# Sorted expert tiles of the first half: gathered from stored tokens in place of a scatter and a reload

## The diff under test

The first half's normalised tokens are stored in token order (`token_rows`). For each token VectorE forms two one-hot rows from its sorted row: its place in the tile (128 wide) and its tile, the latter times the token's batch offset and times its partition. TensorE multiplies them over all batches and choices, which gives for every place and tile the number of the token that belongs there. GpSimd then gathers each sorted tile with one indirect DMA straight into SBUF. In the attention stages, two tiles are gathered at step 16, the others after GpSimd has counted the stage done; group 3's statistics on VectorE and its rstd on GpSimd also move behind that count. In the expert stages with one choice, the last group's turning, logits, routing and the second half's sort come one tile later, on VectorE the routing two tiles later. The second half keeps the scatter and the reload.

```diff
+    def invert(R):
+        bank = take(R.name, "source")
+        sem.wait_ge(K.inverted, R.indexed0 // HALVES + R.k)
+        terms = [(R.at_place[c][:, b, :], R.ids[c][:, b, :]) for c in range(R.k) for b in range(HB)]
+        filled(products(bank[:, 0:2 * R.NT], terms), R.name, "source")
...
-            if R.k == 1 and tile == 0:
+            if R.k == 1 and tile == 1:
                 tokens_turned(R, 3)
-            if R.k == 1 and tile == 1:
+            if R.k == 1 and tile == 2:
                 logits(R, 3)
-            if R.k == 1 and tile == 3:
+            if R.k == 1 and tile == 4:
                 sort_half(R, 1)
...
             if b == 15:
                 sort_half(A.then, 0)
+            if b == 16:
+                sources(A.then)
+        end()
         tokens_stats(A.then, 3)
-        end()
...
+    def one_hots(R, c):
+
+        rows = R.rows_f[c][:, 0:HB]
+        if c == 0:
+            dve.tensor_copy(R.counts, R.counts_u)
+        chained(dve.tensor_scalar(R.at_tile, rows, 1.0 / S, 0.5 - 0.5 / S, ALU.mult, ALU.subtract))
+        chained(dve.tensor_scalar(R.tile_of, R.at_tile, ROUND1, ROUND1, ALU.add, ALU.subtract))
+        dve.tensor_tensor(R.in_tile[c], R.counts[:, 0:R.NT].unsqueeze(1).broadcast_to([128, HB, R.NT]),
+                          R.tile_of.unsqueeze(2).broadcast_to([128, HB, R.NT]), ALU.is_equal)
+        chained(dve.scalar_tensor_tensor(R.place_of, R.tile_of, -float(S), rows, ALU.mult, ALU.add))
+        dve.tensor_tensor(R.ids[c][:, :, 0:R.NT], R.in_tile[c],
+                          R.counts[:, S:S + HB].unsqueeze(2).broadcast_to([128, HB, R.NT]), ALU.mult)
+        dve.tensor_tensor(R.ids[c][:, :, R.NT:2 * R.NT], R.in_tile[c],
+                          R.counts[:, S + HB:S + HB + 1].unsqueeze(2).broadcast_to([128, HB, R.NT]), ALU.mult)
+        dve.tensor_tensor(R.at_place[c], R.counts[:, 0:S].unsqueeze(1).broadcast_to([128, HB, S]),
+                          R.place_of.unsqueeze(2).broadcast_to([128, HB, S]), ALU.is_equal).then_inc(K.inverted, 1)
+
+    def sources(R):
+
+        key = (R.name, "source")
+        parts = bank_of(key)[:, 0:2 * R.NT].rearrange("p (h t) -> p t h", h=2)
+        sem.wait_ge(K.filled, K.fill[key])
+        empty(dve.tensor_reduce(R.source_f, parts, AX.X, ALU.add), key)
+        sem.wait_ge(*K.emptied_at(key))
+        dve.tensor_copy(R.source, R.source_f).then_inc(K.sources, 1)
...
+        if half == 0:
+            for c in range(R.k):
+                one_hots(R, c)
...
-            if R.k == 1 and tile == 0:
+            if R.k == 1 and tile == 2:
                 route(R, 3)
-            if R.k == 1 and tile == 2:
+            if R.k == 1 and tile == 3:
                 sort_half(R, 1)
...
-            if 16 <= b < 20:
-                scatter(A.then, 0, range(2 * (b - 16), 2 * (b - 16) + 2))
+            if b == 16:
+                sorted_tokens(A.then, range(0, 2))
             for n in K.loads_of(A.name, b):
                 split_weights(n)
+        sem.wait_ge(K.p_split, A.split0 + 2 * B)
+        pool.memset(K.ended[:, :], 0.0).then_inc(K.stage_done, stages.one())
+        sorted_tokens(A.then, range(2, 2 * GB))
         rstd(slice(0, 128), group(3))
-        end()
+        sorted_tokens(A.then, range(2 * GB, A.then.NT))
...
-            scatter(N.then, 0, range(HB))
+            pool.memset(K.ended[:, :], 0.0).then_inc(K.stage_done, stages.one())
+            sorted_tokens(N.then, range(N.then.NT))
+            return
         end()
...
+    def sorted_tokens(R, tiles):
+
+        sem.wait_ge(K.tokens_stored, 16 * (NG // HALVES) * (R.number + 1))
+        sem.wait_ge(K.sources, R.number + 1)
+        for tile in tiles:
+            n, j = R.where[tile]
+            pool.indirect_dma_start(R.rows(n)[:, j, :], None, R.token_rows,
+                                    bass.IndirectOffsetOnAxis(ap=R.source[:, tile:tile + 1], axis=0),
+                                    bounds_check=HB * S - 1, oob_is_err=False).then_inc(K.tiles_gathered[n], 16)
...
-        load_tiles(A.then, 0)
+            if b == 13:
+                store_tokens(A.then)
```

More of the change, by code:

```diff
@@ L26 @@
 ROUND0 = 2.0 ** 23
+ROUND1 = 1.5 * 2.0 ** 23
 STAGE = 640
@@ L180, in __init__ @@
         self.table_of = sb("table_of", [128, len(STAGES)], F32)
+        self.ended = sb("ended", [128, 1], F32)
         self.row_index = sb("row_index", [128, 2, B], U32)
@@ L208, in __init__ @@
         n_sorted = sorted_tiles(2)
-        self.sorted_in, self.sorted_out = (
-            [nc.dram_tensor(f"sorted_{way}{half}", [n_sorted * S, D], F32, kind="Internal").ap()
-             for half in range(HALVES)] for way in ("in", "out"))
+        self.sorted_in = nc.dram_tensor("sorted_in", [n_sorted * S, D], F32, kind="Internal").ap()
+        self.sorted_out = [nc.dram_tensor(f"sorted_out{half}", [n_sorted * S, D], F32, kind="Internal").ap()
+                           for half in range(HALVES)]
+        self.token_rows = nc.dram_tensor("token_rows", [HB * S, D], F32, kind="Internal").ap()
         self.x1_dram = nc.dram_tensor("x1_dram", [128, B * D], F32, kind="Internal").ap()
@@ L222, in __init__ @@
         self.x1_saved, self.x1_back = [sem(f"x1_saved{g}") for g in range(NG)], sem("x1_back")
-        self.scattered = [sem(f"scattered{half}") for half in range(HALVES)]
+        self.scattered, self.tokens_stored = sem("scattered"), sem("tokens_stored")
+        self.inverted, self.sources = sem("inverted"), sem("sources")
         self.tiles_loaded = [sem(f"tiles_loaded{n}") for n in range(HALVES * -(-n_sorted // GB))]
+        self.tiles_gathered = [sem(f"tiles_gathered{n}") for n in range(-(-n_sorted // GB))]
         self.results_saved = [sem(f"results_saved{half}") for half in range(HALVES)]
@@ L630, in __init__ @@
         self.half_chunks = len(self.chunks) // HALVES
-        self.rows_in = [v[0:NT * S, :] for v in K.sorted_in]
+        self.rows_in = K.sorted_in[0:NT * S, :]
         self.rows_out = [v[0:NT * S, :] for v in K.sorted_out]
-        self.in_tiles = [v.rearrange("(t p) d -> p t d", p=S) for v in self.rows_in]
+        self.in_tiles = self.rows_in.rearrange("(t p) d -> p t d", p=S)
         self.out_tiles = [v.rearrange("(t p) d -> p t d", p=S) for v in self.rows_out]
@@ L672, in __init__ @@
         self.expert_w, self.expert_b = small(HALVES * self.NT_ROW, U32), small(HALVES * self.NT_ROW, U32)
+        self.token_rows = K.token_rows
+        self.counts_u, self.counts = small(S + HB + 1, U32), small(S + HB + 1, BF16)
+        self.at_tile, self.tile_of, self.place_of = small(HB), small(HB, BF16), small(HB, BF16)
+        self.source_f, self.source = small(NT), small(NT, U32)
+        at = AREA - D - NT * D
+        self.at_place = [K.carve(at + HB * S // 2 * c, HB * S // 2, BF16).rearrange("p (b s) -> p b s", b=HB)
+                         for c in range(k)]
+        at += k * HB * S // 2
+        self.ids = [K.carve(at + HB * NT * c, HB * NT, BF16).rearrange("p (b n) -> p b n", b=HB) for c in range(k)]
+        at += k * HB * NT
+        self.in_tile = [K.carve(at + HB * NT // 2 * c, HB * NT // 2, BF16).rearrange("p (b t) -> p b t", b=HB)
+                        for c in range(k)]
+        assert at + k * HB * NT // 2 <= AREA - D
         self.w1, self.w2 = K.moe_w1, K.moe_w2
@@ L1199, in dense @@
                 sort_half(A.then, 0)
+            if b == 16:
+                invert(A.then)
         end()
@@ L1255, in feed_forward @@
                 router_hidden(N.then, r)
+            if half == 1:
+                invert(N.then)
             for r in (2 * half, 2 * half + 1):
@@ L1298, in turn_chunk @@
             bank = take(name, "tiles", n)
-            sem.wait_ge(K.tiles_loaded[n], R.chunk_loads[n])
+            loaded = K.tiles_loaded if R.chunks[n][0] else K.tiles_gathered
+            sem.wait_ge(loaded[n], R.chunk_loads[n])
             for j in range(m):
@@ L2564, in feed_forward @@
             sort_half(N.then, 0)
+            sources(N.then)
             for r in (2, 3):
@@ L2978, in prepare_sort @@
         pool.iota(R.tile_no_u[0:1, :], pattern=[[1, R.NT]], base=0, channel_multiplier=0)
+        pool.iota(R.counts_u[:, 0:S], pattern=[[1, S]], base=0, channel_multiplier=0)
+        pool.iota(R.counts_u[:, S:S + HB], pattern=[[S, HB]], base=0, channel_multiplier=0)
+        pool.iota(R.counts_u[:, S + HB:S + HB + 1], pattern=[[1, 1]], base=0, channel_multiplier=1)
         for v in R.sums[0] + R.sums[1]:
@@ L2981, in prepare_sort, with scatter @@
         ins.then_inc(K.sort_ready, 1)
-    def scatter(R, half, batches):
-        sem.wait_ge(K.rows_zeroed, 16 * HALVES)
-        sem.wait_ge(K.tokens_normed, NG * R.number + NG // HALVES * (half + 1))
+    def scatter(R):
+        sem.wait_ge(K.rows_zeroed, 16)
+        sem.wait_ge(K.tokens_normed, NG * R.number + NG)
         for c in range(R.k):
[L2988 to L2992, removed]
+            sem.wait_ge(K.indexed, R.indexed0 + R.k + c + 1)
+            for b in range(HB):
```

(30 more changed lines are left out.)

## What the kernel has to compute

```python
for each layer:
    x = x + attention(layernorm(x), ctx)
    x = x + feed_forward(layernorm(x))

# L0m, L3m: one expert a token (128 -> 512 -> 128)
expert = argmax(n @ wr + br)
out = gelu(n @ w1[expert] + b1[expert]) @ w2[expert] + b2[expert]

# L2m: two experts a token, weighted
logits = silu(n @ rw1 + rb1) @ rw2 + rb2
w = softmax over the two largest logits
out = n + sum over the two of w * (silu(n @ we1 + be1) @ we2 + be2)
```

## The kernel as it stood

| | |
|---|---|
| median of 3 runs | 1186.86 us (1181.87 to 1187.91) |
| profiled execution, its own time | 1180.25 us |
| its span | 1178.5 us |
| busy: PE, DVE, ACT, POOL | 876.0 (74%), 825.5 (70%), 709.4 (60%), 557.3 (47%) us |
| chain that ended last, by engine | PE 33%, DVE 28%, ACT 14%, issue 12%, POOL 7%, DMA 4% |
| in that chain, scatter into `sorted_in` | POOL L2990 3% |

### Its profile

The page is one execution under the profiler, slowest core; times in us unless marked ns, Lnnn a source line. Parts: engine busy times, 40 slices in busy tenths (PEclk is TensorE's granted clock), DMA queues, the critical chain, the costliest instruction groups (busy, mean ns, idle before and its releaser), DMA issues.

```text
span 1178.5 us, 35741 instructions
## 1 busy us (share of the span) xinstructions
PE 876.0 (74%) x14275; PEld 664.8 (56%) x14340; DVE 825.5 (70%) x2234; ACT 709.4 (60%) x1441; POOL 557.3 (47%) x580
## 2 busy tenths in 40 slices
PE   3687748878999665688988488989289855777683
PEld 2455547736777444255675256766278733555682
DVE  4676737878878797688877577757656848676553
ACT  4877545766655665676557467666367674764331
POOL 3474755456567245254451422222551575657334
PEclk9787859989999977799999699999689977887787
DMA  4330142131010000100001000000142221110223
GB/s 111 91 97 28 53 111 80 54 84 37 29 38 21 32 23 22 51 22 12 4 4 46 1 3 4 5 3 2 36 134 67 66 77 41 37 37 28 61 86 88
DMA packets 63040, 53.75 MB, mean 46 GB/s; under 512 B 13915, under 2 KB 51291, under 8 KB 62685
## 3 DMA queue, kind: packets, MB, share of 16 engines
q1 hardware_dynamic: 57100, 42.25, 12.5%
q0 software_dynamic: 4096, 8.40, 2.3%
q10 hardware_dynamic: 1683, 0.81, 0.3%
HBM read 34.22 MB, written 16.25 MB: 43 GB/s over the span
## 4 chain that ended last, share of the span: by engine, by line
PE 33%; DVE 28%; ACT 14%; issue 12%; POOL 7%; DMA 4%; POOLq 1%; ACTq 0%; SPq 0%; DVEq 0%
PE psum L740 12%; PE psum L1324 3%; DVE area L2039 3%; POOL sorted_in L2990 3%; DVE stats L2020 2%; PE psum L1342 2%; ACT xn L1438 2%; DVE negm L2180 2%; ACT area L1414 1%; PE psum L882 1%; DVE x L2582 1%; DVE area L2212 1%; PE psum L964 1%; PE psum L747 1%; DVE area L2363 1%
## 5 line engine op out<-in xcount | busy, mean ns | idle before, releaser
L1414 ACT ACTIVATE area<-psum 128x512 bf16<-128x512 f32 (+2 forms) x164 | 85.6, 537 | 125.5 <-PE psum L740 66.2
L2039 DVE TENSOR_TENSOR area<-psum,area 128x512 bf16<-128x512 f32 (+3 forms) x156 | 92.8, 619 | 39.4 <-ACT area L1414 38.0
L2793 POOL TENSOR_TENSOR moe<-stage,moe 128x512 bf16<-128x512 f32 x47 | 54.4, 1157 | 106.9 <-ACT moe L1409 106.9
L2693 DVE TENSOR_TENSOR area<-area 128x512 bf16<-128x512 f32 x106 | 74.0, 703 | 43.6 <-ACT area L1937 31.5
L1598 ACT ACTIVATE area<-psum 77x1024 f32<-77x1024 f32 (+1 forms) x96 | 92.7, 1016 | 18.0 <-PE psum L893 11.5
L1324 PE MATMUL psum<-xT_hi,moe 128*128 128x128 bf16 x848 | 98.4, 227 | 4.8 <-DVE xT_lo L2039 2.8
L1342 PE MATMUL psum<-moe,area 128*128 x424 | 84.3, 279 | 2.3 <-DVE area L2693 2.2
L1324 PE MATMUL psum<-xT_lo,moe 128*128 128x128 bf16 x424 | 84.4, 227 | 0.0
L2786 POOL TENSOR_SCALAR rstd<-moments 128x4 f32<-128x4 f32 (+1 forms) x49 | 13.4, 274 | 148.3 <-DVE moments L2024 145.2
L1324 PEld LDWEIGHTS psum<-xT_hi,moe 128*128 x848 | 76.4, 102 | 9.3 <-issue 6.3
L2920 POOL TENSOR_TENSOR area<-area 128x640 bf16<-128x640 f32 x64 | 79.2, 1258 | 0.0
(11 more groups left out here) (276 smaller groups left out, 3027.4 us busy)
## 6 DMA issues: line engine op xcount, KB each, us to landing
area<-sorted_in SPq DMA_DIRECT2D x22, 256.0 KB, 3.8
sorted_out<-area SPq DMA_DIRECT2D x22, 256.0 KB
stage<-in_w_L0m SPq DMA_DIRECT2D x16, 256.0 KB, 2.8
stage<-in_w_L2m SPq DMA_DIRECT2D x16, 256.0 KB, 2.8
stage<-in_w_L3m SPq DMA_DIRECT2D x16, 256.0 KB, 2.7
sorted_in<-area SPq DMA_DIRECT2D x2, 1472.0 KB, 7.4
stage<-in_w_L2a SPq DMA_DIRECT2D x8, 320.0 KB, 3.2
stage<-in_w_L1x SPq DMA_DIRECT2D x6, 320.0 KB, 3.0
```

What stands on the lines that cost most here:

```text
L1414: ins = act.activation(out, bank, ACT.Copy)
L2039: ins = dve.tensor_tensor(out, bank, high, ALU.subtract)
L2693: dve.tensor_tensor(R.HL[u], R.HF[u], upper(R.HF[u]), ALU.subtract).then_inc(K.tile_split, tiles.one())
```

## On the chip

Run time went up by 1.2%.

The changed kernel takes 1200.31 us (median of 9 runs, 1197.31 to 1203.38) against 1184.58 us before (median of 10). The ratio is 1.0124, with a 95% interval of 1.0093 to 1.0155: 15.7 us slower. The profiled execution took 1206.4 us by itself, its span is 1204.4 us; that of before took 1180.25 us. The two profiles so lie 26 us apart, further than the medians, because stretches that the change leaves alone also differ: 14.6 of the 26 us lie in them.

What follows compares the result with a forecast made beforehand. The prediction placed the effect at the three borders into expert stages: about 1 us gained in each of two one-choice stages, 0 in the two-choice stage, summing to -2 us; likeliest 1185 us, range 1174 to 1196 us.

Steps and rivals of the forecast that it cites:

- The delay by the one-hots: VectorE before the expert stages: comparison and six smaller operations take some 3 us per choice; TensorE's attention ends about 3 us later.
- The start of the one-choice stages: L0m and L3m: of 6.5 us from last first-half scatter to TensorE's start on sorted tiles, 2 to 3 us are kept.
- The second half is what a one-choice stage ends by: L0m and L3m: second-half tiles follow its row index by eight scatters and a reload, which stay; sorting comes 1.5 to 2 us later.
- net gain of about 1 us for each stage: L0m and L3m: about 1 us is left in each one-choice stage after the second half's later sort.
- I count 0 there: Two-choice stage L2m: no gain; two sets of one-hots, 6 us, end about 855 us, TensorE starting at 856.93 us before.
- The way it would end slower: GpSimd's wait for sources and queue of 15 or 23 gathers delay second-half scatters: 4 us per one-choice stage, giving 1195 us.

## Looking back

### Why the prediction was wrong

The prediction gave 1185 us, about 2 us faster than before, in a range of 1174 to 1196 us; the kernel took 1200.3 us against 1184.6 us. The loss has two causes. One is the one-hots on VectorE and what hangs on them: put alone into the kernel before, they cost 7.2 us. The other is the order of GpSimd's queue, which takes the gain of the shorter hand-over and more. In the two-choice stage L2m 23 gathers stand ahead of the second half's scatters: the stage was 6.1 us longer, of which 5.8 us vanished when eight of those scatters were left out. At the first one-choice stage, L0m, the rstd of the last group stands behind gathers: the stretch around its begin was 6.1 us longer, of which 5.2 us vanished when that rstd was put behind four gathers in all, not eight. These stretches hold the delay by the one-hots too and come from one profile each, so they are not to be added to the 7.2 us. With the two-choice stage put back alone the kernel took 1194.5 us, with the one-choice stages put back alone 1193.2 us (1185.9 us before): each side carries about half. With the rstd moved the kernel took 1198.0 us in four runs, too few to show the gain in the whole time.

- **The delay by the one-hots, "some 3 us for each choice".** Right in mechanism, and near in size: they took 2.4 us for one choice (144.7 to 147.1 us), and the last attention steps came 2.5 us later in L0x and 2.4 us in L3x. The 1024-element comparison took 1.22 us; the prediction had scaled it from a 128x512 subtraction of 703 ns. The Trainium skill, "VectorE: DVE Perf Modes", section "The perf-mode tier table (the rule you actually need)", gives a two-input operation of 2048 bf16 elements 1224 ns in the doubled mode, and its section "What auto-detection actually checks" ties this mode to a step of 1 or -1 in every tensor; here an operand is broadcast along its innermost dimension, and 1024 elements took that time, so the trace agrees with a single rate.
- **The start of the one-choice stages: of the 6.5 us from the last scatter to TensorE's first turn, 2 to 3 us were to be gained.** This step failed in L0m. It counted the first gathers' arrival and not what ScalarE does before the first copy. TensorE's turn of the first chunk came at 173.97 us in place of 168.67 us, that is 0.8 us later after 4.5 us of earlier drift are taken off, and the first product at 180.23 us in place of 171.25 us, 4.5 us later after the same. ScalarE's program writes group 3's tokens before it copies the turned chunk; they wait for a GpSimd rstd that the change puts behind six gathers issued after the border. With it behind two of these, turn to copy shrank from 4.8 to 1.1 us. Even then the first product came 1.0 us later than before, with the one-hots' 2.5 us in it, and not 2 to 3 us earlier: the third and the fourth of the first chunk's gathers also stand behind the border, and from the last of them to the turn it is 4.9 us, where it was 6.5 us from the last scatter.
- **The second half is what a one-choice stage ends by, and its sort comes 1.5 to 2 us later.** Right in mechanism, too small in size. After the drift is taken off, the second half's tiles came 6.6 us later in L0m: 4.5 us from the late first product and 3.6 us from the later sort (row index 12.4 us after the first product, not 8.8 us), less 1.4 us that scatter and reload took less. The 3.6 us hold a lower granted clock too, 0.78 against 0.94. The forecast of a net gain of about 1 us for each stage so missed in L0m, +6.1 us. For L3m, 0.0 us, it was near: without the one-hots that stretch was 2.3 us shorter than before, and they take 2.4 us there.
- **"I count 0 there", the two-choice stage.** This step failed as well. The stage's begin came out as forecast: the stretch before it gained 1.0 us, and without one-hots 3.7 us. But the count stopped at the begin. GpSimd then has 23 gathers at 1.3 us, 30 us, where before it had done its 16 first-half scatters when the stage began, and the second half's 16 scatters stand behind them. The last was issued 35.5 us after the first turn, not 19 us; TensorE waited 3.6 us, and the stage was 6.1 us longer. The missed term in numbers: 39 issues of 1.3 us are 51 us, of which 15.6 us pass before the first turn; with the last scatter's landing and the reload, about 5 us, the rows come 41 us after that turn, and before the change they were turned 38 us after it.
- **The way it would end slower.** The prediction named GpSimd's wait and queue, with 4 us at each one-choice stage. The queue was the danger, but for the second half only in the two-choice stage; in the one-choice stages GpSimd had been free for 7 to 8 us when the second half's row index came.

What stays open: the two parts do not add up cleanly. One-hots alone cost 0.59% (0.25 to 0.93), gathers without them 0.16% (-0.06 to 0.37), both together 1.24%. Taking the one-hots out of the changed kernel gave back 12.8 us by the ratios, adding them to the kernel before cost 7.2 us, so their share of the 15.7 us lies between nearly half and four fifths. In the stretches that the change touches (11.2 us longer in the changed kernel, 5.1 us without one-hots, 5.6 us with one-hots alone) they are worth 6.1 and 5.6 us. Part of this blur is TensorE's clock: at the begin of L0m its mean granted value, from the first product to the second half's row index, was 0.94 before, 0.78 in the changed kernel, 0.69 without the one-hots and 0.58 with the one-hots alone. Whether the rest is scatter of the medians was not settled.

### What to carry to other kernels

When a scatter and a reload are replaced by gathers, count the issues of the engine that makes them, for all the work that stands behind them in its queue and not only up to the first tile: here 16 issues became 23, each 1.3 us, and the other half's scatter paid. Work moved behind a stage border needs its consumers looked up on every engine, since one in-order program (a copy behind a normalisation) joins a late vector of 4 numbers to the first tile. And index arithmetic that stands before the statistics and reciprocals on which the next step hangs delays that step by its whole length, 2.5 us here; whether it is free at a place where its engine waits anyway was not tried.

### What the runs showed of the hardware

A gather of 128 rows of 512 bytes into SBUF costs GpSimd 1.00 us and 0.30 us to the next, as a scatter does (0.98 us and 0.30 us), but it lands 3.0 us after its issue in the median, up to 5.3 us, while the 256 KB reload by SyncE, four tiles in one, landed after 3.3 us in the median (3.8 us in the kernel before). So the hand-over by gathers saved little for the first chunk: its last gather of the four was issued at 169.11 us and TensorE could turn at 173.97 us, 4.9 us later, against 6.5 us from the last scatter to the turn before.

Stretches that nothing changed moved by several us between executions: from the begin of L1x to that of L2f2 (553.7 us before) the seven changed kernels lost between 3.7 and 8.4 us against the one profile of before, the kernel after 7.6 us and the one-hots alone 3.8 us. TensorE was busy there for 440.0 us before and for 443.0 to 447.3 us in the others, with nearly the same number of matmuls and a mean granted clock of 0.93 before and 0.91 to 0.93 in the others, so most of this drift goes with the time that TensorE takes for the same work.
